# A decoder layer with experts: copies, turnings and products moved at the handover, in the middle and at the end

**Trace summary.** One profiled execution on the slowest core, in us unless ns is written; L12 is line 12 of the kernel. 1 busy time (PEld: TensorE's weight loads), 2 busy tenths in 40 slices (PEclk: granted clock), 3 DMA queues, 4 the chain that ended last, 5 costly groups with the idle time before them and its releaser, 6 DMA issues.

```text
span 156.1 us, 3470 instructions
## 1 busy us (share of the span) xinstructions
PE 141.9 (91%) x1147; PEld 88.8 (57%) x1148; DVE 120.3 (77%) x339; ACT 107.2 (69%) x215; POOL 53.0 (34%) x95
## 2 busy tenths in 40 slices
PE   6997999988989999999988988999999899999760
PEld 5455676443423333333423358898888688899630
DVE  5888786999587888887897274789972998794982
ACT  3135779468595888687869778697798688968300
POOL 8077100115595795949594600201000000000201
PEclk9999999999999999999999999999999999999975
DMA  5960433750205233424240000520004300000011
GB/s 154 305 242 0 201 99 127 192 144 0 71 2 134 52 100 123 140 68 132 74 134 4 0 0 8 196 75 0 4 0 153 118 0 4 0 0 2 2 34 34
DMA packets 7203, 12.21 MB, mean 78 GB/s; under 512 B 825, under 2 KB 2962, under 8 KB 7186
## 3 DMA queue, kind: packets, MB, share of 16 engines
q1 hardware_dynamic: 7042, 11.93, 25.3%
q10 hardware_dynamic: 144, 0.07, 0.1%
HBM read 10.93 MB, written 1.06 MB: 77 GB/s over the span
## 4 chain that ended last, share of the span: by engine, by line
PE 51%; DVE 14%; issue 13%; POOL 9%; ACT 6%; DMA 5%; POOLq 1%; DVEq 0%; ACTq 0%
PE bank L949 13%; PE bank L973 12%; DVE region_j L1177 5%; PE bank L838 5%; PE bank L711 3%; PE bank L820 3%; PE bank L826 3%; PE bank L800 2%; POOL split L418 2%; PE bank L682 2%; DMA region_p<-weights 2%; PE bank L702 2%; DMA region_x<-x_t_w 2%; POOL qx L427 2%; PE bank L695 2%
## 5 line engine op out<-in xcount | busy, mean ns | idle before, releaser
L1177 DVE CUSTOM_DVE_ANT_0 region_j<-bank,mbias 128x512 bf16<-128x512 f32 x64 | 41.5, 688 | 9.7 <-PE bank L800 9.0
L600 ACT ACTIVATE region_p<-bank 128x512 f32<-128x512 f32 x64 | 34.8, 600 | 13.9 <-PE bank L826 13.6
L973 PE MATMUL bank<-h_parts,split 128*128 128x256 f32 (+1 forms) x156 | 32.0, 328 | 1.6 <-DVE h_parts L1332 1.6
L949 PE MATMUL bank<-x_parts,split 128*128 128x256 f32 (+1 forms) x156 | 31.6, 329 | 0.0
L973 PEld LDWEIGHTS bank<-h_parts,split 128*128 128x128 f32 x156 | 23.9, 189 | 5.2 <-DVE h_parts L1332 2.6
L949 PEld LDWEIGHTS bank<-x_parts,split 128*128 128x128 f32 x156 | 23.6, 189 | 3.1 <-issue 0.4
L402 POOL TENSOR_TENSOR rstd<-vare,row 128x2 f32<-128x2 f32 x6 | 4.7, 781 | 60.7 <-DVE vare L1123 60.7
L418 POOL TENSOR_TENSOR split<-raw,split 128x512 fp32r<-128x512 f32 x18 | 22.9, 1275 | 0.3 <-ACT split L503 0.2
L838 PE MATMUL bank<-region_p,vx 128*16 128x256 f32 x256 | 19.2, 384 | 0.0
L520 ACT ACTIVATE region_m<-bank,col 128x256 f32<-128x256 f32 (+1 forms) x26 | 13.6, 553 | 6.5 <-PE bank L949 6.5
L1332 DVE TENSOR_TENSOR h_parts<-region_p,h_parts 128x512 fp32r<-128x512 f32 x18 | 12.4, 689 | 4.5 <-ACT h_parts L530 4.1
(11 more groups left out here) (156 smaller groups left out, 211.3 us busy)
## 6 DMA issues: line engine op xcount, KB each, us to landing
raw<-w SPq DMA_DIRECT2D x18, 256.0 KB, 2.7
region_p<-weights SPq DMA_DIRECT2D x8, 256.0 KB, 3.7
heads<-region_p SPq DMA_DIRECT2D x1, 768.0 KB, 3.2
kx<-heads SPq DMA_DIRECT2D x12, 64.0 KB
region_p<-ctx_w SPq DMA_DIRECT2D x1, 640.0 KB, 5.6
kx<-heads SPq DMA_DIRECT2D x12, 48.0 KB
region_m<-mask SPq DMA_DIRECT2D x1, 512.0 KB, 7.0
region_x<-x_t_w SPq DMA_DIRECT2D x1, 320.0 KB, 2.9
```

What stands on the lines that cost most here:

```text
L600: act.activation(pt[:, (2 * r + s) % (2 * GH), 512 * j:512 * j + 512], a_bank(("T", r, j, s))[:, :], ACT.Exp, scale=HEAD_SCALE).then_inc(a ...
L949: mm = pe.matmul(bank[s % 4][:, cols], lhs[2 * o][:, w], rhs[:, b:b + n, :].rearrange("p b n -> p (b n)"), start=(k == 0), stop=(k == 2))
L973: mm = pe.matmul(down_bank(g)[:, 0:width], lhs[2 * o + 1][:, (hc + i) * P:(hc + i + 1) * P], rhs[:, s % SLOTS, i * width:(i + 1) * width], ...
L1177: dve.tensor_tensor_reduce(junk[:, n % 4, :], v_bank(("S", r, q, s))[:, :], mbias[:, q, :], 1.0, LOWEST, ALU.add, ALU.max, rowmax[:, 2 * b ...
```

**Starting point.**

| | before |
|---|---|
| time, median of 3 runs | 158.09 us (158.04 to 158.65) |
| time of the profiled execution | 157.97 us |
| span of the profiled execution | 156.1 us |
| mean granted TensorE clock | 0.982 |
| PE busy | 141.9 us (91%) |
| DVE busy | 120.3 us (77%) |
| ACT busy | 107.2 us (69%) |
| POOL busy | 53.0 us (34%) |
| chain that ended last | PE 51%, DVE 14%, issue 13%, POOL 9%, ACT 6%, DMA 5% |

**Reference program.**

```python
logits = xf @ gate_w + gate_b
top_w, top_i = jax.lax.top_k(logits, 2)
gw = jax.nn.softmax(top_w, axis=-1)
combine = (gw[:, :, None] * jax.nn.one_hot(top_i, 8)).sum(axis=1)
for e in range(8):
    h = jax.nn.gelu(xf @ w1[e] + b1[e], approximate=False)       # hidden 512
    out = out + combine[:, e:e + 1] * (h @ w2[e] + b2[e])
shared = jax.nn.gelu(xf @ ws1 + bs1, approximate=False) @ ws2 + bs2
x = _layernorm(x + out + shared)
```

**Modification.** High parts of steps 29, 31 and 33 go from VectorE to ScalarE. At the handover from attention to experts the order of `up(1)`, the value products, `o7` and the turning of batch 0's weights changes, and ScalarE's two copies come one step later. Batch 1's weights are turned one step sooner and copied two steps sooner. The bias product of the last group becomes the first of its sum. The sums of groups 9 and 10 come one step earlier on VectorE, and batch 0's last scaling goes behind the moments of batch 1.

```diff
--- before.py
+++ after.py
@@ -279,7 +279,7 @@
         FINAL = len(groups) - 1
 
         def by_vector(s):
-            return s % 4 == 0 if s < SECOND else s % HC == 0 if s < THIRD else s % 2 == 1
+            return s % HC == 0 if s < THIRD else s == TOTAL - 1
 
         def v_highs(s):
             return sum(by_vector(k) for k in range(s + 1))
@@ -642,15 +642,15 @@
                     act.wait_ge(turn_full, full("att2_t1"))
                     act.activation(att2_t[:, :], turn[:, 0:S], ACT.Identity, bias=bv_col[:, :]).then_inc(turn_free, 1)
                 hidden_high(s)
-                if s == 0:
+                if s == 1:
                     take_values(STEPS - 1)
-                if s == 1:
+                if s == 2:
                     act.wait_ge(comb0_full, 1)
                     act.activation(comb_t[0:EX, :], bank[7][0:EX, 0:S], ACT.Copy).then_inc(comb0_free, 1)
                 if s == 5:
                     act.wait_ge(turn_full, full("x2_t1"))
                     take_x2(1, turn[:, 0:S], turn_free)
-                if s == SECOND + 2 + AHEAD:
+                if s == SECOND + AHEAD:
                     act.wait_ge(comb_stored, 16)
                     act.wait_ge(down_done, last_step[0] + 1)
                     take("comb_t1", comb_t[0:EX, :], turn[0:EX, 0:S])
@@ -963,6 +963,10 @@
                     pe.wait_ge(wl_ready, 2 * o + 2)
                 if hc == 0 and g >= 3:
                     pe.wait_ge(mul_done, g - 2)
+                if g == FINAL and hc == 0:
+                    pe.wait_ge(turn_free, full("comb_t1"))
+                    pe.matmul(down_bank(g)[:, 0:S], b2r[:, :], comb_t[0:EX, :], start=True, stop=False,
+                              skip_group_check=True)
                 wait_high(s)
                 width = n * S
                 for lhs, rhs in ((w_high, h_high), (w_low, h_high), (w_high, h_low)):
@@ -972,13 +976,11 @@
                         end = rhs is h_low and i == 2 - n
                         mm = pe.matmul(down_bank(g)[:, 0:width], lhs[2 * o + 1][:, (hc + i) * P:(hc + i + 1) * P],
                                        rhs[:, s % SLOTS, i * width:(i + 1) * width],
-                                       start=(hc == 0 and i == 0 and lhs is w_high and rhs is h_high),
-                                       stop=(end and s == last_step[g] and o > 0), skip_group_check=(o == 0))
-                if s in (last_step[0], last_step[FINAL]):
+                                       start=(hc == 0 and i == 0 and lhs is w_high and rhs is h_high and g != FINAL),
+                                       stop=(end and s == last_step[g] and g > 0), skip_group_check=(o == 0))
+                if s == last_step[0]:
                     pe.wait_ge(in_b2, 16)
                     pe.wait_ge(comb0_free, 1)
-                    if g:
-                        pe.wait_ge(turn_free, full("comb_t1"))
                     mm = pe.matmul(down_bank(g)[:, 0:S], b2r[:, :], comb_t[0:EX, :], start=False, stop=True,
                                    skip_group_check=True)
                 mm.then_inc(down_done, 1)
@@ -1020,20 +1022,20 @@
             pe.wait_ge(v_free, max(k for k in v_no.values() if k % 3 == 0) + 1)
             up(0)
             for_vector(v_after_t1[LAST - 1])
+            pe.wait_ge(v_free, len(v_tiles))
+            up(1)
             for k in range(KT):
                 values(STEPS - 1, k)
-            pe.wait_ge(v_free, len(v_tiles))
+            pe.wait_ge(a_free, len(a_tiles))
+            up(2)
+            turn_other("o7")
             pe.wait_ge(comb_ready, 1)
             for q in range(QT):
                 mm = pe.transpose(bank[7][0:EX, q * P:(q + 1) * P], comb[:, q, :], ident)
             mm.then_inc(comb0_full, 1)
-            up(1)
-            turn_other("o7")
-            pe.wait_ge(a_free, len(a_tiles))
-            up(2)
             up(3)
             turn_other("att2_t1")
-            between = {0: "wo1", 2: "x2_t1", 4: "gate1", SECOND + 2: "comb_t1", THIRD + 3: "fin0"}
+            between = {0: "wo1", 2: "x2_t1", 4: "gate1", SECOND + 1: "comb_t1", THIRD + 3: "fin0"}
             for s in range(TOTAL):
                 if steps[s][0] == 2 and s == last_step[1] + 1:
                     pe.wait_ge(comb0_free, 1)
@@ -1333,7 +1335,7 @@
                                   ALU.subtract).then_inc(low_ready, 1)
 
             def lag(g):
-                return last_step[g] + AHEAD + (1 if g == FIRST else -1 if g == EX - 1 else 0)
+                return last_step[g] + AHEAD + (1 if g == FIRST else -1 if g >= EX - 1 else 0)
 
             ended_at = {lag(g): g for g in range(FINAL)}
             for s in range(TOTAL):
@@ -1366,8 +1368,6 @@
                 if s == THIRD + 4:
                     dve.wait_ge(turn_full, full("fin0"))
                     norm(0, in_tiles(turn))
-                if s == THIRD + 5:
-                    norm_end(5, 0, fin, fin_ready, in_tiles(turn))
             accumulate(FINAL - 1)
             accumulate_end(FINAL - 1)
             accumulate(FINAL)
@@ -1377,6 +1377,7 @@
             chain[0] += 2
             dve.wait_ge(v_chain, chain[0])
             norm_moments(1)
+            norm_end(5, 0, fin, fin_ready, in_tiles(turn))
             dve.wait_ge(rstd_ready, 6)
             for q in range(QT):
                 t = 2 + q
```

**Estimate beforehand.** TensorE was taken to bound the expert phases except at three places, with VectorE setting the end from 144.2 us. Gains 0.2 + 0.85 + 1.35 = 2.4 us, so 158.09 - 2.4 = 155.7 us, range 154.9 to 156.9.

**After the run.** The edit saved 1.5% of the run time.

| | before | after |
|---|---|---|
| time, median of 4 runs | 158.06 us (157.85 to 158.65) | 155.83 us (155.45 to 157.26) |
| time of the profiled execution | 157.97 us | 156.21 us |
| its span | 156.1 us | 154.3 us |
| mean granted TensorE clock | 0.982 | 0.991 |
| PE busy | 141.9 us | 141.7 us (92%) |

The ratio is 0.9846, 95% interval 0.9805 to 0.9888: 1.5% faster, 2.2 us by the medians.

A forecast was written before the change was run, and what follows sets the result against it.

The forecast's parts named there:

- Middle, 0.85 us, kept to the end: Second batch's weights: taken about 3 us sooner, closing TensorE's hole; 0.85 us, kept because TensorE runs gapless to the tail.
- Tail, 1.35 us: From 144.2 us, where VectorE sets the end: scaling 0.72, one high part 0.42 and 0.21 us of waiting leave its path.
- handoffs: Tail: part of the waiting between operations on VectorE's path goes; counted as 0.21 us.
- The bias product adds nothing of its own: Tail: the bias product of 0.69 us leaves the end, but ran beside VectorE's sums, so no gain was counted.
- Handover, 0.2 us: Attention to experts: other products fill TensorE's idle 0.39 and 0.44 us, against a new bank wait; net gain 0.2 us.
- the foreseen wait for VectorE's bank: Handover: the second up product needs a bank that VectorE empties only after the o6 turning; no separate size given.
- ScalarE could fall behind: Last phase, a likeliest loss: ScalarE gets 0.84 + 0.63 us of work a step against TensorE's 1.43 us.
- the first store could hold back the last ones: End of kernel, a likeliest loss: the first output store is now issued just ahead of the last ones; no size given.

**Why the prediction was right, and which terms were off.**

Forecast was 155.7 us, by a gain of 0.2 us at the handover from attention to the experts, 0.85 in the middle, where batch 1's weights arrive, and 1.35 in the tail, behind the turning of batch 0's output sums; measured was 155.83 us, ratio 0.9846 (0.9805 to 0.9888). **The main cause is the tail.** Behind the first norm of the last phase VectorE's chain sets the end, and four operations left it, the high part of step 33, both operations of the ninth sum, and batch 0's last scaling: from the turning of batch 0's sums to batch 1's last sum it took 6.97 us before, 5.31 us after, and 5.31 us in a kernel with the tail edits alone. The middle is the second cause: its gap of TensorE gave 0.88 us, and 0.87 us in a kernel with the middle edits alone.

- *Middle, 0.85 us, kept to the end: right.* The weights left ScalarE 3.27 us sooner, VectorE's idling of 2.45 us before their first use vanished, and the stretch from the second output projection to the turning of batch 0's sums fell from 46.38 to 45.50 us. A kernel with these edits alone had 45.51 us there, and the same tail as before, 6.97 us, so the gain was not given back.
- *Tail, 1.35 us: right mechanism, sized too small by 0.31 us.* The prediction counted 0.72 for the scaling, 0.42 for the high part and 0.21 for handoffs. The first two are durations. An operation gives back the time from its start to the next one's start, 0.65 and 0.34 us. And the sum of group 9, the ninth sum, was put under "handoffs" while its two operations stood in the chain with 0.34 and 0.33 us. 0.34 + 0.34 + 0.33 + 0.65 = 1.66 us, as measured.
- *The bias product adds nothing of its own: wrong.* True of the order before, where it ran beside VectorE's sums, but those became shorter. With the product put back at the end in the changed kernel, VectorE idles 0.42 us for it and the tail up to the last sum takes 5.62 instead of 5.31 us. So 0.31 us of the gain hangs on this edit.
- *Handover, 0.2 us: wrong, 0.02 us.* Both idle times of TensorE, 0.39 and 0.44 us, did go, and the foreseen wait for VectorE's bank came, 0.56 us, so idling fell by 0.27 us. The prediction took it that less idling is time gained. But TensorE was busy 6.96 instead of 6.71 us. Up products of two steps, back to back before, were pulled apart, which took 0.12 us more from start to start, and the one behind the new wait took 0.11 us more; this split is read from two traces and no kernel isolates it. All kernels with the new order had 7.52 us from the first up product to the second output projection, those with the old one 7.54 or 7.55.
- *ScalarE could fall behind, the first store could hold back the last ones: neither happened.* With the tail edits TensorE's stretch up to the turning was as long as without them (45.50 against 45.51 us), and from the last scaling to the end it was 2.73 us before and after.
- *Not foreseen:* the last two turnings ran at the 2.4 GHz level (0.52 us) instead of the 1.2 GHz level (0.69 us), 0.16 us. The length of the tail bears on it. By the mean clocks of the windows, the eight traced executions fell to the low level, as an estimate, between 6.8 and 9.9 us behind the turning of batch 0's sums. These last turnings start 7.3 us behind that point before and 5.7 us behind it after, ahead of every fall seen. It can go either way in a long tail: a kernel with the tail as before still had the high level, and the kernel before itself did not, though TensorE had been busy 5.70 and 5.72 us of the same 6.97 us.
- *That the time came within 0.13 us is partly luck.* The terms were off by 0.18 us too much at the handover and by 0.03, 0.31 and 0.16 us too little in the middle, in the tail and in the clock. By stretches the gain from the first up product to the end was 2.72 us, 0.3 us more than the forecast of 2.4; by the medians it was 2.2 us, 0.2 us less. The medians also hold the start ahead of that product, which moves from run to run: in the changed kernel's profiled execution it was 0.93 us late.

The tail's edits do not add up one by one. Undone alone in the changed kernel the four edits cost 1.31 us (scaling), 1.07 (sums a step later), 0.52 (high parts) and 0.31 (bias product), 3.21 us in all, against 1.66 for all of them together. Each one put back stands where the others no longer hide its wait: the scaling waits 0.58 us for GpSimd's power, the low part waits for its high part. What stays open is 0.29 us of idling of VectorE in the kernel with the late sums, which the trace puts down to no releaser; that the three waits ahead of its sum take this time is argued, not shown.

The Trainium skill (VectorE: DVE Perf Modes, section "Rules for kernel authors") advises for chained operations to cut their number, not their semaphores. This case agrees: four operations fewer in VectorE's last chain gave 1.66 us. But the number alone does not give the size: the scaling, 0.73 us long, cost 1.31 us when it alone was put back, for the wait that came with it.

**What to carry to other kernels.**

Price an operation that leaves a gapless chain by the time from its start to the next one's start, and list every operation that leaves the stretch, also those that are only moved a step. Before calling something hidden, ask whether the same change shortens what hides it. And count a filled idle time only net of what the filling costs: here TensorE idled 0.27 us less at the handover and was busy 0.25 us more.

**What the runs showed of the hardware.**

- The start moves from execution to execution. In eight executions the first up product began between 89.85 and 93.21 us, though nothing ahead of it differs, which is more than the change's whole gain. A load of 268 KB landed 6.2 us behind its issue before, 7.1 after, and 8.2 us in the latest one, which had also run 3.4 us at the 1.2 GHz level. From that product to the last sum, equal stretches of different runs agree within 0.02 us, but for one of 0.14, where a broadcast landed later. Behind the last sum it took 5.23 to 5.25 us in the six executions that still had the 2.4 GHz level in the last turnings, and 5.39 and 5.40 us in the two that had the 1.2 GHz level.
- On VectorE a next operation that does not need the one in front starts 0.33 to 0.34 us behind the start of one of 0.42 us; one that reads its result starts 0.53 us behind it (145.10 to 145.63, high to low part) or 0.46 us (148.12 to 148.58, product to addition). An independent operation placed between the two hid 0.1 to 0.2 us (0.46 - 0.34 and 0.53 - 0.34).
- GpSimd's power on two columns took 0.69 us with VectorE idle, and as much beside its scaling or its product from a bank, 0.80 to 0.81 us where a high part stood before the low part, and 1.07 us where it began beside a low part, which reads two tensors of the local memory. So in the changed kernel batch 0's power was 0.26 us longer than before, and part of what the scaling would wait for. The Trainium skill (GPSIMD Engine Reference, section "Specifications") says that GpSimd shares its SBUF interfaces with VectorE, with contention against instructions of two SBUF inputs. These runs agree.
